# A mixture-of-experts layer on one core: the first tile list from one row of a running tally, by rounding, in fewer steps

### What does this kernel compute?

```
x = x + attention(batchnorm(x @ W_attn)) @ W_proj ... ; x = layernorm(x)      # 32 batches x 256 tokens x 128
logits = ln(x) @ router_w.T + router_b                                        # 8 experts
topw, topi = top_k(softmax(logits), 2);  topw /= sum(topw)
y_e = gelu(ln_e(x) @ w1[e].T + b1[e]) @ w2[e].T + b2[e]                       # hidden width 512
out = layernorm(x + sum of topw[k] * y_topi[k])
```

### What was edited?

The counts after 18 batches are taken, in step 22, from one row of TensorE's tally in bank 7, as count / 128 less the base; a matmul of ones with that row spreads them over the partitions in step 23. Whole tiles are made by adding and subtracting 2^23 around an offset of 127/256, that is by rounding. The list starts in step 24 and has seven pieces in place of fourteen: the look-up takes the differences from one part to the next, so that the comparison's result can be multiplied and summed as it is. The second list uses rounding in place of the shift, with as many instructions as before.

```diff
+        n0_row = sb("n0_row", [1, 2, E])
+        base_row = sb("base_row", [1, 2, E])
+        halves = sb("halves", [P, 2, 2, E])
+        BELOW, WHOLE = 127.0 / 256, 2.0 ** 23
...
+        LIST0_AT = COUNT0 + 3
...
-                if known == COUNT0:
+                if known == COUNT0 + 2:
                     pe.wait_ge(s_wc, E)
                     pe.wait_ge(s_n0, 1)
-                    mm(bank[6][:, 0:2 * E], ones_h[:], n0_h[:], start=True, stop=True).then_inc(s_n0t, 1)
+                    mm(bank[6][:, 0:2 * E], ones[0:1, :], n0_row[:].rearrange("p k e -> p (k e)"), start=True,
+                       stop=True).then_inc(s_n0t, 1)
...
-                if known >= COUNT0:
-                    list_first_group(2 * (known - COUNT0))
+                if known >= LIST0_AT:
+                    list_first_group(2 * (known - LIST0_AT))
...
-                if known >= COUNT0:
-                    list_first_group(2 * (known - COUNT0) + 1)
+                if known >= LIST0_AT:
+                    list_first_group(2 * (known - LIST0_AT) + 1)
                 if has[4]:
                     v.wait_ge(s_rk, b4 + 1)
+                    if b4 == NB0:
+                        v.scalar_tensor_tensor(out=n0_row[:], in0=rkb[0:1, 0], scalar=1.0 / P, in1=base_row[:],
+                                               op0=ALU.mult, op1=ALU.subtract).then_inc(s_n0, 1)
...
                 if n == 0:
-                    pg.settle()
-                    with nc.allow_low_precision(reason="whole numbers up to NT"):
-                        v.tensor_reduce(n0_h[:], oh_all[:, 0:NB0 * TPB].rearrange("p t k e -> p (k e) t"),
-                                        AXX, ALU.add).then_inc(s_n0, 1)
+                    v.wait_ge(s_n0t, 1)
+                    counts = bank[6][:, 0:2 * E].rearrange("p (c e) -> p c e", c=2)
+                    op(v.tensor_scalar(halves[:, FULL], counts, -BELOW, WHOLE, ALU.add, ALU.add))
+                    op(v.tensor_scalar(halves[:, UP], counts, BELOW, WHOLE, ALU.add, ALU.add))
+                if n in range(1, 7):
+                    pg.settle(listed[0])
+                if n == 1:
+                    op(v.tensor_scalar(tiles[:, FULL:ALL], halves[:], -WHOLE, None, ALU.add))
                 if n == 2:
-                    v.wait_ge(s_n0t, 1)
-                    op(v.tensor_copy(n0[:].rearrange("p c e -> p (c e)"), bank[6][:, 0:2 * E]))
-                if n in range(3, 14):
-                    pg.settle(listed[0])
+                    spread_parts(0)
+                    op(v.tensor_scalar(look[:, 0, :, 0, 1:E + 1], tiles[:, FULL], -float(P), float(CAP), ALU.mult, ALU.add))
                 if n == 3:
-                    op(v.tensor_copy(tiles_i[:, FULL], n0[:]))
-                    op(v.tensor_scalar(tiles_i[:, UP], n0[:], P - 1.0, None, ALU.add))
+                    op(v.tensor_tensor(cmp[:, 0, :, 0:E + 1], j_iota[:, 0:1].unsqueeze(1).to_broadcast([P, 2, E + 1]),
+                                       start[:, 0, :, 0:E + 1], ALU.is_ge))
                 if n == 4:
-                    op(v.tensor_scalar(tiles_s[:, FULL:ALL], tiles_i[:, FULL:ALL], P.bit_length() - 1, None,
-                                       ALU.logical_shift_right))
+                    op(v.tensor_tensor(picked[:, 0, :, :, 0:E + 1],
+                                       cmp[:, 0, :, 0:E + 1].unsqueeze(2).to_broadcast([P, 2, 2, E + 1]),
+                                       look[:, 0, :, :, 0:E + 1], ALU.mult))
                 if n == 5:
-                    op(v.tensor_copy(tiles[:, FULL:ALL], tiles_s[:, FULL:ALL]))
+                    sum_part(0)
+                listed[0] = pg.n
                 if n == 6:
-                    spread_parts(0)
-                if n == 7:
-                    compare_parts(0)
-                if n == 8:
-                    count_parts(0)
-                if n == 9:
-                    pick_part(0)
-                if n == 10:
-                    take_part(0)
-                if n == 11:
-                    sum_part(0)
-                if n == 12:
-                    finish_table(0)
-                listed[0] = pg.n
-                if n == 13:
                     v.sem_inc(s_tabp, 1)
...
-                    op(v.tensor_scalar(tiles_s[:, ALL], tiles_i[:, ALL], P.bit_length() - 1, None,
-                                       ALU.logical_shift_right))
+                    op(v.tensor_scalar(raised[:], raised[:], 1.0 / P, WHOLE, ALU.mult, ALU.add))
```

More of the change, by code:

```diff
@@ L296, in build @@
         s_scat = [sem("s_scat0"), sem("s_scat1")]
-        n0_h = sb("n0_h", [P, 2 * E], F16)
-        n0 = sb("n0", [P, 2, E])
+        n0_row = sb("n0_row", [1, 2, E])
+        base_row = sb("base_row", [1, 2, E])
+        halves = sb("halves", [P, 2, 2, E])
+        BELOW, WHOLE = 127.0 / 256, 2.0 ** 23
         base = sb("base", [P, 2, 2, NPART])
         FULL, UP, ALL = range(3)
-        tiles_i, tiles_s = sb("tiles_i", [P, 3, 2, E], I32), sb("tiles_s", [P, 3, 2, E], I32)
+        raised = sb("raised", [P, 2, E])
         tiles = sb("tiles", [P, 3, 2, E])
@@ L509, in _ @@
                 last = PARTS[g] - 1
[L510 to L514, removed]
+                if g == 0:
+                    pg.did(pool.iota(look[:, 0, :, 0, 0:1], [[0, 2], [0, 1]], base=0, channel_multiplier=P,
+                                     allow_small_or_imprecise_dtypes=True))
+                    pg.did(pool.memset(look[:, 0, :, 1, 1:last], 1.0))
+                    pg.did(pool.memset(look[:, 0, :, 1, 0:last + 1:last], 0.0))
+                else:
+                    pg.did(pool.iota(look[:, g, 0, 1, 0:last], [[0, g + 1], [1, E]], base=0, channel_multiplier=0,
+                                     allow_small_or_imprecise_dtypes=True))
+                    pg.did(pool.iota(look[:, g, 1, 1, 0:last], [[0, g + 1], [1, E]], base=0, channel_multiplier=0,
+                                     allow_small_or_imprecise_dtypes=True))
+                    pg.did(pool.memset(look[:, g, :, 1, last:last + 1], E - 1.0))
                 pg.did(pool.memset(base[:, g, :, last:last + 1], float(DUMMY)))
@@ L522, in _ @@
             pg.did(pool.memset(eps_1[:], EPS_POST * EPS_FFN))
+            pg.did(pool.iota(base_row[:], [[0, 2], [CAP // P, E]], base=0, channel_multiplier=0,
+                             allow_small_or_imprecise_dtypes=True))
             pg.did(pool.iota(j_iota[:], [[NTILE0, 2]], base=0, channel_multiplier=1, allow_small_or_imprecise_dtypes=True))
@@ L1405, in list_second_group @@
                     ends = bank[7][:, 0:2 * E].rearrange("p (c e) -> p c e", c=2)
-                    op(v.scalar_tensor_tensor(out=tiles_i[:, ALL], in0=ends, scalar=P - 1.0, in1=first,
+                    op(v.scalar_tensor_tensor(out=raised[:], in0=ends, scalar=P * BELOW, in1=first,
                                               op0=ALU.add, op1=ALU.subtract))
@@ L1413, in list_second_group @@
                     v.sem_inc(s_pad, 1)
-                    op(v.tensor_scalar(tiles_s[:, ALL], tiles_i[:, ALL], P.bit_length() - 1, None,
-                                       ALU.logical_shift_right))
+                    op(v.tensor_scalar(raised[:], raised[:], 1.0 / P, WHOLE, ALU.mult, ALU.add))
                     op(v.tensor_tensor(used[:], reach[:, :, 1:E + 1], reach[:, :, 0:E], ALU.subtract))
                 if n == 2:
-                    op(v.tensor_copy(tiles[:, ALL], tiles_s[:, ALL]))
+                    op(v.tensor_scalar(tiles[:, ALL], raised[:], -WHOLE, None, ALU.add))
                     op(v.tensor_tensor(count[:, :, 0, :], tiles[:, UP], used[:], ALU.subtract))
```

### What does the profiler show before the change?

How to read it: one execution, slowest core, us unless ns; L and a number is a source line. 1 busy time by engine, 2 the same in 40 slices (tenths; PEclk the granted TensorE clock), 3 DMA queues, 4 the chain that set the end, 5 groups by cost and what they waited for, 6 DMA issues and landing times.

```text
span 417.2 us, 14557 instructions
## 1 busy us (share of the span) xinstructions
PE 400.9 (96%) x3446; PEld 385.9 (92%) x3446; DVE 280.2 (67%) x1674; ACT 324.4 (78%) x832; POOL 314.4 (75%) x605
## 2 busy tenths in 40 slices
PE   7999999999997999999999999999999999999990
PEld 7968899998896999999999999999999999999990
DVE  2444799999999667665555555446766666566664
ACT  1228799999997787888888888888788888888862
POOL 7000288888888898888878777748888888788886
PEclk9999999999999999999999999999999999999997
DMA  9999611111115434554443455533333433333211
GB/s 228 314 402 394 163 42 56 48 48 50 48 50 158 100 95 141 144 137 120 118 116 105 122 162 159 158 105 88 109 101 105 108 107 106 100 87 113 74 34 44
DMA packets 45491, 51.69 MB, mean 124 GB/s; under 512 B 6611, under 2 KB 37075, under 8 KB 45411
## 3 DMA queue, kind: packets, MB, share of 16 engines
q1 hardware_dynamic: 37312, 31.46, 27.8%
q0 software_dynamic: 7728, 18.51, 13.1%
q10 hardware_dynamic: 370, 0.80, 0.6%
HBM read 28.23 MB, written 21.72 MB: 120 GB/s over the span
## 4 chain that ended last, share of the span: by engine, by line
PE 61%; DVE 20%; POOL 8%; issue 8%; DMA 1%; ACT 1%; DVEq 0%; SPq 0%; POOLq 0%
PE bank L878 23%; PE bank L893 23%; POOL r_z L616 5%; POOL out L622 4%; DVE x_all L1267 3%; PE bank L695 3%; PE bank L868 3%; DVE st L1279 2%; DVE lg L1240 2%; DVE masked L1216 2%; DVE ix L1295 2%; PE bank L686 2%; DMA x_all<-x 1%; PE bank L744 1%; DVE x_all L1289 1%
## 5 line engine op out<-in xcount | busy, mean ns | idle before, releaser
L878 PE MATMUL bank<-xT 128*128 128x128 f32 x1136 | 151.3, 276 | 0.0
L893 PE MATMUL bank<-w2T,xT 128*128 x1136 | 150.4, 276 | 0.2 <-DVE yt L1441 0.2
L893 PEld LDWEIGHTS bank<-w2T,xT 128*128 128x128 f32 x1136 | 138.3, 192 | 0.4 <-issue 0.4
L878 PEld LDWEIGHTS bank<-xT 128*128 128x128 f32 x1136 | 138.0, 192 | 0.0
L930 ACT ACTIVATE xT<-w1T,zero_col 128x512 f32 x139 | 100.4, 722 | 41.0 <-issue 36.7
L1441 DVE TENSOR_TENSOR yt<-bank,b_bc 128x128 f32<-128x128 f32 x142 | 41.4, 292 | 91.7 <-PE bank L893 82.6
L622 POOL DMA_INDIRECT out<-xT,xg x71 | 75.6, 1064 | 17.6 <-issue 16.4
L609 POOL DMA_INDIRECT queue<-xT,xg x71 | 72.1, 1015 | 20.5 <-POOL idle L607 17.1
L1071 ACT ACTIVATE xT<-bank 128x512 f32<-128x512 f32 x142 | 82.0, 578 | 2.2 <-PE bank L878 2.2
L588 POOL DMA_INDIRECT queue<-x_all x64 | 62.2, 972 | 12.2 <-issue 7.6
L930 ACT ACTIVATE xT<-bank,one_col 128x128 f32<-128x128 f32 x142 | 52.0, 366 | 8.7 <-PE bank L868 2.5
(11 more groups left out here) (227 smaller groups left out, 723.6 us busy)
## 6 DMA issues: line engine op xcount, KB each, us to landing
xg<-queue SPq DMA_DIRECT2D x71, 129.5 KB, 2.1
xg<-queue SPq DMA_DIRECT2D x71, 67.5 KB, 2.1
x_all<-x SPq DMA_DIRECT2D x16, 256.0 KB, 6.1
xT<-x_t SPq DMA_DIRECT2D x8, 512.0 KB, 9.9
w1r<-w_t SPq DMA_DIRECT2D x8, 256.0 KB, 5.9
w2T<-w_t SPq DMA_DIRECT2D x8, 256.0 KB, 11.6
queue<-xT,xg POOLq DMA_INDIRECT x71
out<-xT,xg POOLq DMA_INDIRECT x71
```

The costliest lines, as they stand in the source:

```text
L878: last = mm(bank[2 + s][:, h * P:(h + 1) * P], w1c[:, (q - 1) % WR, h * P:(h + 1) * P], xgT[:, s, :], start=True, stop=True)
L893: last = mm(bank[4 + s][:, 0:P], hs[:, s, h, :], w2T[:, bass.ds(e, 1), h, :].rearrange("p a d -> p (a d)"), start=(h == 0), stop=(h == HC ...
```

### How fast was the old version?

| | |
|---|---|
| measured, median of 3 | 419.24 us (419.1 to 419.45) |
| profiled execution, its time | 418.88 us |
| profiled execution, its span | 417.2 us |
| TensorE busy | 400.9 us (96%) |
| VectorE busy | 280.2 us (67%) |
| ScalarE busy | 324.4 us (78%) |
| GpSimd busy | 314.4 us (75%) |
| mean granted TensorE clock | 0.993 |

### Did it help?

New time over old: 0.9971, so close to no change.

The kernel after takes 418.28 us (median of 42 runs, 416.57 to 421.11), the kernel before 419.27 us in the same sessions (418.05 to 422.66). The two medians lie 0.99 us apart; the ratio of the runs, 0.9971 with a 95% interval of 0.9958 to 0.9983, gives 1.2 us saved, between 0.7 and 1.8. The profiled execution of after took 416.69 us, with a span of 415.0 us and a mean granted clock of 0.992.

A forecast was written before the change was run, and what follows sets the result against it. TensorE was taken to set the pace at 2.81 us a step, with VectorE falling behind in steps 21 to 28. Of 2.58 us to be had, 0.5 is lost: 2.1 us saved, 417.1 us forecast, range 416.4 to 418.3.

The forecast's parts named there:

- TensorE sets the pace: Attention steps up to the change: TensorE's rank matmul follows 2.81 us after the last one, without a wait.
- VectorE has about 0.6 us of slack: VectorE ends step 20 0.63 us before TensorE's step 21 needs it, so can lag some 0.6 us unfelt.
- at most 2.58 us can be had: Steps 21 to 28: 2.80 us over eight steps of 2.81, of which 0.22 for the L851 matmul stays.
- the new matmul costs 0.1 us: The added one-row float32 matmul was to cost TensorE 0.1 us.
- VectorE's remaining lag: VectorE 1.2 us behind over six steps, wins back 0.2 to 0.3, 0.6 is slack: TensorE loses 0.3 to 0.4.
- The two terms of the sum: TensorE's losses: 0.3 to 0.4 us by VectorE falling behind, and 0.1 us by the new float32 matmul.
- a list instruction just ahead of the residual: In three steps the residual waits for a list instruction: some 0.09 us each, plus an estimated 0.1 us of waiting.
- the gain is carried to the end: Behind the list, loads, attention's end and first expert tile move up together; the TensorE-led expert stage keeps the gain.
- The strongest way to the other side: Attention-to-expert handover hangs on GpSimd scatters or row loads, absorbing the gain: 419.2 us; within 0.2% had chance 0.08.
- Faster by over 0.2%: Whole kernel time: chance 0.90, against 0.08 for within 0.2% and 0.02 for slower.
- The sum: Whole saving: 2.58 us to be had less 0.5 us of TensorE's losses, 2.1 us saved.

### Why the time fell by 1.2 us, where 2.1 was forecast

The main cause: VectorE's work for the first tile list no longer holds TensorE up in most of attention steps 21 to 28. TensorE needs 2.81 us a step when nothing stops it. From its rank matmul of step 21 to that of step 29 it took 25.28 us before and 23.64 us after, 1.64 us less. Work put back on VectorE, unread, brings the loss back: the old reduction alone made the stretch 1.00 us longer, four small instructions 0.89 us, both together 2.57 us, to 26.21; with nobody waiting for the end of the four, their 0.89 us became 0.08.

The whole times agree with this but are coarse. With both put back the kernel took 419.25 us, level with the 419.27 us of before (ratio 1.0003, interval 0.998 to 1.0026), while the kernel after took 418.28 us (ratio 0.9971, interval 0.9958 to 0.9983). The load put back was heavier than the old one: its stretch is 0.93 us longer than before, which the interval of the whole time does not resolve. So the runs show what the 1.64 us of the stretch are, and not that nothing outside it contributes. The parts ahead of it and behind it differ between the traces of before and after by 0.13 and 0.4 us, less than the 3.6 and 1.1 us by which they scatter among eight traces.

Point by point:

- **That TensorE sets the pace and VectorE has about 0.6 us of slack: right in kind.** Before, the reduction put the residual of step 21 off by 1.12 us, and TensorE's step grew by 0.57 (3.38 in place of 2.81): 0.55 was hidden. After the change TensorE runs steps 21 and 22 at 2.82 and 2.81 us without a wait. Put back, the reduction costs TensorE 0.79 us over the whole stretch when nothing waits for its end, as some of the hidden part comes out in later steps. That the slack is there once is seen in the sums: the reduction put back costs 1.00 us, the four small ones 0.89, both together 2.57.
- **That at most 2.58 us can be had** (25.28 us less eight steps of 2.81, and less the 0.22 us of the matmul that spreads the table in step 28): nothing contradicts it, and the stretch gained 1.64.
- **That the new matmul costs 0.1 us: mis-sized. It measured 0.52 us.** The step that holds it takes 3.33 us in place of 2.81. The prediction took it for a matmul of 16 columns behind others. It has one row of float32 weights, and their load did not run ahead under the matmul before it: it started 0.44 us after the load in front of it, where full-height loads follow at 0.23. With the row in a zeroed tile of 128 partitions the step took 3.04 us. The trace of before could have warned: in its set-up a one-row float32 matmul of 8 columns starts 0.29 us after a full-height one, and the next matmul 0.32 us after it, where full-height ones follow at 0.15. And VectorE, which needs the result in step 24, waited 0.19 us for it; the prediction had no such term. The Trainium skill, "TensorE: Matmul & The Clock Gate", section "Why this matters for your kernels", puts a single matmul of 32 rows at the same time as one of 128. Carried over to one row, that would make the height of no account; here a height of one cost 0.29 us more than 128, so for this shape, between full-height float32 neighbours, the measurement decides.
- **That VectorE's remaining lag costs TensorE 0.3 to 0.4 us: near in number, by luck.** It is 0.42 us in the trace (0.33 of it in step 26), and that with the slow matmul step hiding a part. When that step was cut by 0.29 us, the stretch shortened by 0.11 only, as step 25 now ended in a wait for VectorE: there the lag costs 0.60 us (23.53 less 22.48, less 0.23 for the matmul and 0.22 for the table's spread). The two terms of the sum were added as if apart, but they cover one another.
- **That a list instruction just ahead of the residual costs its own 0.09 us and an estimated 0.1 us of waiting: too small.** One such instruction moved the residual by 0.27 us, and 0.08 us when nothing waited for its end; with the reduction put back as well it was 0.52 us (0.87 in place of 0.35), for a reason that no run shows. Four small instructions cost the stretch 0.89 us with the waits and 0.08 us without. The Trainium skill, "VectorE: DVE Perf Modes", section "The DRAIN you can't avoid", has it that the next operation starts only when the pipeline is empty, but that one which is not held starts earlier; with the wait gone, the residual started 0.08 us after the small instruction (98.50 and 98.58 us), and the trace agrees. The same section reports that for eight tensor copies a semaphore after each cost nothing extra, and the page's section "Rules for kernel authors" advises to save operations and not semaphores. Here the same four operations cost 0.81 us less without the semaphores and the wait for them; for small operations with a wait behind them the measurement decides, and the waits were the thing to save.
- **That the gain is carried to the end: right, as far as the scatter lets one see.** From step 29 to the end are 296.2 us before and 295.8 us after, and 295.7 to 296.8 us in all eight traces. The strongest way to the other side, a handover to the expert stage that absorbs all of the gain, did not come about.
- **The total: 417.1 us forecast, 418.28 measured, inside the range of 416.4 to 418.3 by 0.02 us.** On runs that scatter from 416.57 to 421.11, that it lies inside and not just outside is chance. Faster by over 0.2% had a chance of 0.90: the ratio gives 0.29%, with an interval of 0.17 to 0.42, so likely but not quite certain. The sum gave 2.1 us. The trace shows 1.64 us in the list's steps, and the timed runs 1.2 us (0.7 to 1.8), which agree within the interval. Most of the gap between 2.1 and 1.64 is the matmul's 0.4 us. The further 0.4 us between trace and runs are not resolved: the start of the program alone, before any changed step, scattered by 3.6 us.

### What carries over to other kernels?

When small instructions are threaded into a busy engine's steps, count who waits behind them: one placed just ahead of an instruction that waits for all earlier ones cost 0.27 us here, and the same one unwaited 0.08. Savings on an engine with slack do not add up one by one, since the slack is spent once (1.00 and 0.89 us alone, 2.57 together), and a slower step on the other engine gives some of it back. Before adding an instruction of an unusual shape, look for one of that shape in the trace that is at hand. Cut a trace at landmarks on both sides of the change, as scatter elsewhere, here 3.6 us by the load phase, can be larger than the effect of 1.6 us.

### What did the runs show of the hardware that was not expected?

- A float32 matmul with one row of weights and 16 columns lengthened TensorE's step by 0.52 us; with 128 rows, by 0.23 us.
- A small VectorE instruction ahead of one that waits for all earlier ones moved it by 0.27 us; with nobody waiting, by 0.08 us.
- The matmuls on the first loaded tokens ran at very different speeds between executions: 32 of them took 4.02 us in the kernel after and 6.54 us in the run with the reduction put back. In the run with the full-height matmul, where 32 took 5.48 us, a lower granted clock goes with it: a mean of 0.60 between 8 and 12 us, a mix of 1.2 and 2.4 GHz, after TensorE had waited 1.48 us for the data. In the slowest case, with the reduction put back, the trace shows no such drop: the granted clock is 1.00 there, with 20 matmuls in those 4 us where the kernel after has 34. So the cause stays open. The window of the first run and then of the second (us, busy us by engine, granted clock, DMA share, GB/s):

```profile
8.00:12.00 4.00, 4.00 (x24) 4.00 (x24) 2.21 (x4) 1.23 (x4) 1.56 (x5) 0.60 1.20 290
```

```profile
8.00:12.00 4.00, 4.00 (x20) 4.00 (x21) 2.16 (x4) 1.23 (x4) 1.51 (x5) 1.00 1.20 290
```

- A lower clock showed at the handover to the experts too. In the run with the four unwaited instructions the clock was 0.77 between 127 and 131 us, where the kernel after had 1.00, and its part from step 29 to the end is the longest of the eight, 296.8 us:

```profile
127.00:131.00 4.00, 2.96 (x18) 2.31 (x17) 3.76 (x34) 2.44 (x11) 3.50 (x7) 0.77 0.55 191
```
